# Key loads ahead of key stores in the queue, the residual add ahead of a split, and a key block inside the routing wait

## The diff under test

In the queue of SyncE, each load of a key block is issued ahead of the store of the same half, where it stood behind it; the same for the two first Wq blocks and the last two stores. On TensorE, the first two quarters of the first key block are transposed between the second base product and the transposes of the token weights. On VectorE, in the step with m = 7, the residual add of half 0 comes ahead of `split_expert(9)`.

```diff
--- before.py
+++ after.py
@@ -367,15 +367,15 @@
             repeat_weights(1, M_, M_U, 2, 2, 0)
             repeat_weights(2, M_, M_U, 4, 4, 0)
             for half in range(2):
+                key_load(1, half)
                 key_store(0, half)
-                key_load(1, half)
             for half in range(2):
                 repeat_weights(3 + half, A_, A_Z1, half * 4, 4, 1)
+                key_load(2, half)
                 key_store(1, half)
-                key_load(2, half)
             for half in range(2):
+                key_load(3, half)
                 key_store(2, half)
-                key_load(3, half)
 
             def queries(b, par, first=False):
                 if not first:
@@ -397,8 +397,8 @@
                 slot(0, n, dap(Wo, c * 512, [[HQ * D, P], [P * HQ * D, 4], [1, 512]]))
 
             for half in range(2):
+                chunk_load(half, 12 + half, half)
                 key_store(3, half)
-                chunk_load(half, 12 + half, half)
 
 
             sp.wait_ge(r_cp, NT)
@@ -819,6 +819,7 @@
             base_product(0, 3)
             pe.wait_ge(lx_ok, 1)
             base_product(0, 0)
+            keys_part(0)
             weights_to_experts(0, E0)
             pe.wait_ge(rh_cp, 2)
             base_product(0, 1)
@@ -826,7 +827,7 @@
             pe.wait_ge(ct_cp, 1)
             base_product(1, 0)
             base_product(1, 1)
-            for q in range(4):
+            for q in range(1, 4):
                 keys_part(q)
 
             def weight_job(par, j, landed, act=None, dve=None):
@@ -1786,9 +1787,9 @@
             weigh_hidden(2)
             for m in range(E0 // 2):
                 weigh_hidden(m + 3)
-                split_expert(m + 2)
                 if m == 7:
                     add_residual(0)
+                split_expert(m + 2)
                 if m >= 2:
                     stage_keys(m + 2)
             tables(0, wq)
```

## The program it belongs to

```python
def _L0_ffn_ref(x, base_w, base_b, A, B, router_w):
    base_out = jnp.einsum('bsi,oi->bso', x, base_w) + base_b
    res_hidden = jnp.einsum('bsi,ri->bsr', x, A)
    logits = jnp.einsum('bsi,ei->bse', x, router_w)
    probs = jax.nn.softmax(logits, axis=-1)
    topw, topi = jax.lax.top_k(probs, TOP_K)
    topw = topw / (jnp.sum(topw, axis=-1, keepdims=True) + 1e-06)
    combine = jnp.sum(jax.nn.one_hot(topi, num_experts, dtype=x.dtype) * topw[..., None], axis=-2)
    delta = jnp.einsum('bse,bsr,eor->bso', combine, res_hidden, B)
    return base_out + delta * SCALING
# block 1
x = x + _L0_ffn_ref(_L0_cond_ref(x, len0, ...), ...)
# block 2: q, k, v from Wq, Wk, Wv; norm and rotation; softmax over the cache pages and the new keys; Wo; then 8 experts
x = x + _L1_ffn_ref(_L1_cond_ref(x, Wq, Wk, Wv, Wo, ..., k_cache, v_cache, table, seqlens), ...)
```

## Where the time went without the edit

| | |
|---|---|
| median of 3 runs | 1390.73 us |
| the profiled execution, its own time | 1386.42 us |
| its span in the profile | 1384.6 us |
| TensorE matmuls busy | 1345.4 us (97%) |
| VectorE busy | 943.0 us (68%) |
| ScalarE busy | 952.8 us (69%) |
| mean granted TensorE clock | 0.994 |

### Its profile

The page is one execution under the profiler, slowest core; times in us unless marked ns, Lnnn a source line. Parts: engine busy times, 40 slices in busy tenths (PEclk is TensorE's granted clock), DMA queues, the critical chain, the costliest instruction groups (busy, mean ns, idle before and its releaser), DMA issues.

```text
span 1384.6 us, 31161 instructions
## 1 busy us (share of the span) xinstructions
PE 1345.4 (97%) x8789; PEld 1207.7 (87%) x8789; DVE 943.0 (68%) x2781; ACT 952.8 (69%) x2768; POOL 600.0 (43%) x680
## 2 busy tenths in 40 slices
PE   4999999999999999999999999999999999999999
PEld 3876678888888888999999999999999998888876
DVE  6425658776777716788888888888888884333344
ACT  3112259999999936798898988989989984332321
POOL 3100003333333378777777777777777720000000
PEclk9899999999999999999999999999999999999999
DMA  6717875656555377888888888888898884354201
GB/s 191 264 54 190 240 226 173 209 167 191 173 168 181 118 240 259 287 288 301 292 287 273 290 297 300 283 275 289 294 305 300 285 267 135 102 160 141 94 1 61
DMA packets 233385, 299.35 MB, mean 216 GB/s; under 512 B 29194, under 2 KB 168010, under 8 KB 233330
## 3 DMA queue, kind: packets, MB, share of 16 engines
q1 hardware_dynamic: 202130, 193.93, 43.2%
q0 software_dynamic: 31200, 104.73, 22.6%
HBM read 236.59 MB, written 62.01 MB: 216 GB/s over the span
## 4 chain that ended last, share of the span: by engine, by line
PE 61%; issue 26%; POOL 7%; DVE 3%; DMA 1%; ACT 1%; POOLq 0%; SPq 0%; ACTq 0%; DVEq 0%
PE PS L659 51%; PE PS L656 9%; POOL x1T L589 4%; POOL A_ L611 2%; DVE R_ L1542 1%; DVE A_ L1539 1%; DMA M_<-in_L_cond_v_cache,idc 1%; DVE A_ L1542 1%; ACT R_ L1171 1%; DVE A_ L1545 0%; DVE M_ L1545 0%; DMA A_<-in_L_cond_log_dt 0%; POOL M_ L633 0%; DVE M_ L1542 0%; POOL A_ L622 0%
## 5 line engine op out<-in xcount | busy, mean ns | idle before, releaser
L659 PE MATMUL PS<-R_ 128*128 128x512 f32 (+2 forms) x3112 | 768.5, 390 | 2.2 <-DVE R_ L1542 1.8
L659 PEld LDWEIGHTS PS<-R_ 128*128 128x128 f32 (+1 forms) x3112 | 555.7, 188 | 93.9 <-issue 5.2
L1171 ACT ACTIVATE M_<-PS 128x512 f32<-128x512 f32 (+1 forms) x487 | 269.3, 554 | 138.6 <-PE PS L656 69.7
L1542 DVE TENSOR_TENSOR R_<-A_,R_ 128x416 fp32r<-128x416 f32 (+1 forms) x344 | 230.1, 670 | 169.2 <-ACT R_ L1171 166.9
L1171 ACT ACTIVATE R_<-A_ 128x416 fp32r<-128x416 f32 (+1 forms) x344 | 202.4, 598 | 158.9 <-PE PS L659 151.1
L656 PE MATMUL PS<-cst,M_ 128*128 128x128 f32 x1632 | 255.2, 278 | 13.6 <-DMA M_<-in_L_cond_Wq 2.8
L611 POOL DMA_INDIRECT A_<-scratch_kT,idc x212 | 220.6, 1040 | 59.8 <-issue 55.5
L589 POOL TENSOR_TENSOR x1T<-x1T 128x512 f32<-128x512 f32 x80 | 103.1, 1289 | 296.1 <-DVE x1T L1542 296.0
L656 PEld LDWEIGHTS PS<-cst,M_ 128*128 128x128 f32 x1632 | 195.7, 143 | 23.8 <-issue 10.9
L659 PE MATMUL PS<-M_ 128*128 128x128 f32 (+1 forms) x1344 | 197.6, 291 | 3.5 <-DMA M_<-in_L_cond_v_cache,idc 1.9
L659 PE MATMUL PS<-M_,A_ 128*128 128x128 f32 (+3 forms) x1536 | 199.3, 275 | 0.0
(11 more groups left out here) (107 smaller groups left out, 1068.9 us busy)
## 6 DMA issues: line engine op xcount, KB each, us to landing
A_<-scratch_kT SPq DMA_DIRECT2D x300, 128.0 KB
scratch_qT<-M_ SPq DMA_DIRECT2D x32, 512.0 KB, 3.0
M_<-scratch_qT SPq DMA_DIRECT2D x32, 512.0 KB
scratch_oT<-M_ SPq DMA_DIRECT2D x30, 512.0 KB
A_<-scratch_oT SPq DMA_DIRECT2D x8, 1920.0 KB, 10.6
A_<-scratch_kpad POOLq DMA_DIRECT2D x4, 2048.0 KB, 13.2
M_<-in_L_cond_k_cache SPq DMA_DIRECT2D x8, 1024.0 KB, 12.8
scratch_kT<-A_ SPq DMA_DIRECT2D x8, 1024.0 KB, 5.6
```

The source lines that it names most:

```text
L659: return nc.tensor.matmul(o, l, r, start=start, stop=stop)
L1171: return nc.scalar.activation(o, i, ACT.Copy)
L1542: return ve.tensor_tensor(o, a, b, op)
```

## Measured

New time over old: 0.9947, so faster.

The median after is 1381.21 us (7 runs, 1378.34 to 1381.65), against 1390.73 us before (7 runs, 1385.1 to 1391.76). The ratio is 0.9947 with a 95% interval of 0.9927 to 0.9967, so the change is worth 7.4 us of 1390.73, with an interval of 4.6 to 10.2 us. Times are therefore compared only within a series.

The account below looks back on a forecast made before the run. The prediction took TensorE as the bound between 88 and 200 us and after; 1.04 + 1.79 + 1.29 + 2.83 = 6.95 us, taken as 7.5 us with restarts, gave 1383 us, between 1377.5 and 1388.5.

Parts of the forecast that it names:

- the four terms: Four TensorE waits between 88 and 200 us: routing 1.04, key cache load 1.79, residual add 1.29, first Wq load 2.83 us.
- what was added for restarts: Each TensorE pause costs a few tenths more until its rhythm returns, so 6.95 us was taken as 7.5 us.
- the stretch's gain reaches attention: After the changed part the kernel is bound by TensorE, so all of the gain was expected to reach the end.
- The key block inside the routing wait: TensorE stands 1.31 us before transposing the token weights; first key transposes, loaded long before, fit there and gain 1.04 us.
- The two loads ahead of their stores: Key cache and Wq loads, issued before 1 MB stores, land more than 2.83 us earlier; waits of 1.79 and 2.83 us go.
- A store lands later, but the copies come several microseconds after: In the DMA queue, stores land later, but the copies reusing their staging halves come several microseconds after.
- the way to 1398 us: Late stores hold staging halves, so TensorE waits in three or four pairs: some 1398 us; slower by over 0.5%: chance 0.04.
- The residual add ahead of the low part: TensorE's 1.29 us wait for the residual add, behind a split on VectorE, goes because its sums are ready earlier.
- The sum: The gains at the four TensorE waits add up to 6.95 us, taken as 7.5 us with restarts.

## Afterwards

### Why the prediction came out, and where its steps did not

The forecast was 1383 us within 1377.5 to 1388.5 us, a gain of 7.5 us; 1381.21 us was measured, a gain of 7.4 us by the ratio. The size and the place came out. Three of the four terms were too large and one was too small, what was added for restarts was not won, and a statement on the stores was wrong. That 7.5 and 7.4 stand so close is chance: the part of the trace in which the change acts gained 5.97 us.

That part is called the stretch here: TensorE from the start of the eight logit transposes to the start of the first transposes of finished rows.

**Main cause.** TensorE runs this stretch nearly without a gap, and the change makes four of its gaps shorter, above all the two in which it waits for a load. With the order of the queue alone turned round the kernel was 0.38% faster (0.25 to 0.51%), and the stretch 3.93 us shorter; with the whole change it is 0.53% faster (0.33 to 0.73%), and the stretch 5.97 us shorter (99.10 to 93.13 us). The intervals of the two overlap, so it is the stretch and not the time that shows the whole change ahead of the queue order alone. With only the two Wq loads ahead of their stores the stretch was already 2.63 us shorter. The new places of the key block and of the residual add had no effect on the time that could be told from zero when made alone (ratios 0.9996 and 0.9993). That the stretch's gain reaches attention was right: from its end to the first masked scores every trace takes 340.7 us.

**The key block inside the routing wait** was taken as 1.04 us, the length of its transposes. It gave 1.45 us. It runs inside the wait and delays nothing: the token weights' transposes start 12.47 us into the stretch in both traces. In the later place each group of transposes waits for the copy of the one before, so that a group costs 1.3 to 1.4 us there and not the 1.04 us of its own length. That the next wait leaves this gain alone was assumed. With only the key block moved, the wait for the next key load grew by 0.38 us, and with only the two Wq loads moved, which does not touch it, by 0.42 us, so no run shows that the new place lengthens it.

**The two loads ahead of their stores.** The forecast said that such a load, issued as soon as the transposes of its slot are done, lands more than 2.83 us earlier, so that both waits go. This step failed. The waits left were 0.61 and 0.57 us, and the gains were 1.14 us of 1.79 and 2.27 us of 2.83. The load is issued right behind its slot's transposes, but that brings its issue only 1.6 us forward (the key load's from 46.80 to 43.72 us into the stretch, and 1.45 us of these are the key block's; the Wq load's comes to the same). And from there on it is what stands ahead in the queue that sets when it lands, of which the forecast counted only the one store: the key load that TensorE waits for was issued at 138.29 us and TensorE went on at 148.84, 10.55 us later, against 10.06 us before the change (140.02 to 150.08). From 125.6 us on the queue is so full that issuing takes long: the issue of two loads of repeated token weights takes SyncE 7.50 us in the timeline after. When the two key stores ahead of that load were cut from 1 MB to 128 KB each, 1.75 MB less, its wait went to zero, the median landing of a key load went from 11.0 to 5.7 us, and the stretch to 90.99 us. SyncE's rows: the issue of that load before, and then those up to it after:

```profile
140.02 4.02 SPq L322 DMA_DIRECT2D M_<-in_L_cond_k_cache  x1
```

```profile
125.60 3.33 SPq L322 DMA_DIRECT2D M_<-in_L_cond_k_cache  x1
129.03 0.61 SPq L353 DMA_DIRECT2D scratch_kT<-A_  x1
129.68 7.50 SPq L363 DMA_DIRECT2D A_<-scratch_cwT  x2
138.29 0.37 SPq L322 DMA_DIRECT2D M_<-in_L_cond_k_cache  x1
```

The Trainium skill, in "DMA: Bandwidth & Descriptors", section "Queues, rings and completion order", says that on each DMA engine the descriptors of one issuer's ring are taken in ring order. The traces agree: 11.0 us with the 1.75 MB ahead, 5.7 us without.

**"A store lands later, but the copies come several microseconds after"** was wrong. The median landing of a store went from 5.6 to 9.7 us, and the copies into its staging half waited: ScalarE 6.4 us in four waits, VectorE 3.5 us in three. TensorE needs a copy only for its next key transposes, one step of 3.6 us later, and did not stop for them. So the way to 1398 us that the forecast gave, TensorE waiting for late staging halves up to 7 us at a time, did not come about: the longest wait of a copy was 2.8 us. The cost showed in one place: VectorE's copy waited 2.10 us ahead of the residual add, and 0.23 us of TensorE's wait for the add stayed, where none stayed with the add moved alone.

```profile
151.77 0.69 DVE L1673 COPY A_<-PS 128x512 f32<-128x512 f32 x1 [2.10 <-DMA scratch_kT<-A_]
152.38 0.68 DVE L1543 TENSOR_TENSOR A_<-A_ 128x512 f32<-128x512 f32 x1
152.98 2.72 DVE L1540 SCALAR_TENSOR_TENSOR x1T<-PS,biasc,x1T 128x512 f32<-128x512 f32 x4
```

**The residual add ahead of the low part** was taken as 1.29 us and gave 1.08 us where it stands. But with everything else of the change kept and this part undone, the stretch was 93.36 us, only 0.23 us longer: TensorE came 0.91 us later to the Wq load and did not have to wait for it. Its worth in the whole is near 0.2 us, less than one wait differs between executions (0.42 us). That a gain ahead of a load can come back as a wait for it is what the sum of single waits overlooks.

**The sum.** 1.04 + 1.79 + 1.29 + 2.83 = 6.95 us, taken as 7.5 us because each pause costs TensorE a few tenths until it is back in its rhythm; 1.45 + 1.14 + 1.08 + 2.27 = 5.94 us in the stretch. Such a loss exists, but it was not won, since no pause went away. When, with the two short stores, the three pauses of 0.61, 0.23 and 0.57 us did go, the stretch fell by 2.14 us, 0.73 us more than their sum: some 0.24 us for each. The 7.4 us of the timed runs has an interval of 4.6 to 10.2 us that holds both 5.94 and 7.5. The difference of the two medians, 9.5 us, is more than the stretch explains. The kernel before took 1390.73 us there, but 1384.77 and 1385.49 us in two later series, so part of the 9.5 us is likely its own spread. Part may be that the long waits, which can bring the clock down, are gone; the runs do not separate these two.

### What to carry to other kernels

Where a load and a store of the same size share a full queue, put ahead the one that the bounding engine waits for, and count the bytes that stand ahead of it: here about half of the 11.0 us from issue to landing went with 1.75 MB of them. Then look at who waits for what was put back: here the late stores cost ScalarE and VectorE 10 us of waiting, and TensorE almost nothing. When several waits on one engine are closed one after the other, their sum is not the gain: a microsecond won ahead of a load can come back as a wait for it, and on the other side a wait that goes away altogether took some 0.24 us more with it than its own length.

### What the runs showed of the hardware that I had not expected

A wait of about two microseconds can cost TensorE another 1.6 us through its clock, and not in every execution. After a wait of 2.17 us for a key load, with only the key block moved, the granted clock was 0.60 and 0.55 in the next two windows of 2 us, so for most of that time at the lower of its two levels, 1.2 instead of 2.4 GHz, and the work behind it took 1.59 us longer. After a wait of 2.49 us for Wq, with only the residual add moved, it was 0.50 from 190 to 192 us, and the work took 1.58 us longer. Early in attention it fell after waits for the gathered values of 1.86 us (before) and 2.15 us (only the Wq pairs turned round). Yet before the change it stayed at 1.00 after waits of 1.79 and 2.83 us, and in other kernels after 2.21 us (only the Wq pairs) and 2.52 us (only the key block). So the length of the wait alone does not decide it. The fall in attention, before the change (window, its length, PE busy, granted clock, DMA share, GB/s):

```profile
556.00:558.00 2.00, 0.36 (x4) 1.00 1.03 385
558.00:560.00 2.00, 1.78 (x10) 0.69 1.06 386
560.00:562.00 2.00, 2.00 (x10) 0.50 0.76 265
```

The Trainium skill, in "TensorE: Matmul & The Clock Gate", section "What's actually happening", tells of the same two states and says that recent activity decides between them. The traces agree on the two levels (0.50 and 1.00 of full speed). After the change no wait in the stretch is over 0.61 us, and the granted clock is 1.00 throughout it.

The 1.35 us ahead of the stretch are the clock as well. In the window from 40 to 50 us, where TensorE's work is still broken by waits and the change does nothing, it was at 0.84 in the trace before and at 0.60 in the one after:

```profile
40.00:50.00 10.00, 7.73 (x98) 0.84 0.85 289
```

```profile
40.00:50.00 10.00, 8.49 (x89) 0.60 0.85 301
```

All eight traces fall into line: with 0.84 in this window the stretch starts between 93.2 and 93.4 us (before, only the Wq pairs turned round, the whole change without the residual's new place, and the short stores), with 0.58 at 94.8 us (queue order alone) and 0.60 at 94.6 us (after), with 0.50 at 95.5 and 95.4 us (key block alone, residual add alone).

From its first to its last masked scores attention took 606.8 us before, 603.3 us after, 605.6 us with the queue order alone, 607.6 us with the key block alone, 604.6 us with the residual add alone and 604.1 us with the Wq pairs alone, though none of these edits touches it. I had expected two values, set by whether the clock falls. Of these six traces it fell in those with 606.8 and 604.1 us only. TensorE's weight loads also waited for VectorE in these kernels, for the normalised scores: 5.4 us in all at 607.6 us, 1.4 us at 604.1 us. What sets off these waits is not shown. The profiled executions differ by up to 4.3 us in attention, and so the stretch, not the span, was used to compare the traces.
